# Expert attention with half-height score matmuls, a transposed output and an unrolled loop

## What was changed

- The score matmuls use 64 rows each: the head order is changed so that `kblk` holds 8 heads of the upper 64 features and 8 of the lower, and each half gives 256 columns in a bank of its own (8 matmuls per tile in place of 4).
- The output is made transposed (features by row): the values are now the weights and `pt` the data, and the sums come from four more matmuls with a block of ones. The transpose of the output and its ScalarE copy are gone.
- The value bias is folded into the output bias, which is added in the last expert's rounds; the gates are turned there too.
- One DMA loads the weights of all experts; the keys are spread by 8 strided DMAs per expert; for the first expert VectorE writes the blocks with a mask.
- The value projection is first stored in `v_sb` by ScalarE, and copied from there into `vblk`.
- The loop is unrolled, the choice of experts is cut in three parts that stand behind the first three score tiles on VectorE, and the pipeline is one tile shorter (output projection of n-3).

```diff
-                            for b in range(BT):
-                                at = t % NT * 128 + b * NQ
-                                mm = nc.tensor.matmul(s_ps[t % 2][b * NQ:(b + 1) * NQ, :], qt[:, at:at + NQ],
-                                                      kblk[:, :, at:at + NQ], start=True, stop=True)
+                        for b in range(BT):
+                            at = t * 128 + b * NQ
+                            for s in range(2):
+                                rows = slice(64 * s, 64 * s + 64)
+                                mm = nc.tensor.matmul(s_ps[n % 2][b * NQ:(b + 1) * NQ, s, 0:HALF // 2], qt[rows, e % 2, at:at + NQ],
+                                                      S.kblk[rows, e % 2, :, at:at + NQ], start=True, stop=True)
...
-                            nc.tensor.transpose(ot_ps[:, 0:128], on[:, t % 2, :], C("ident")).then_inc(ot_ready, 1)
...
-                            for g in range(4):
-                                for b in range(BT):
-                                    mm = nc.tensor.matmul(
-                                        o_ps[b * NQ:(b + 1) * NQ, g * 36:(g + 1) * 36],
-                                        pt[:, t % 2, g, b * NQ:(b + 1) * NQ],
-                                        by_group[:, :, t % NT * BT + b, :, g], start=True, stop=True)
-                            mm.then_inc(o_ready, 1)
+                        for g in range(4):
+                            rows = slice(g * NQ, (g + 1) * NQ)
+                            for b in range(BT):
+                                nc.tensor.matmul(od_ps[rows, b * NQ:(b + 1) * NQ],
+                                                 S.vblk[:, t % NT * BT + b, g, :],
+                                                 pt[:, t % 2, g, b * NQ:(b + 1) * NQ], start=True, stop=True)
+                        for g in range(4):
+                            mm = nc.tensor.matmul(od_ps[g * NQ:(g + 1) * NQ, 128:256], C("onesblk"), pt[:, t % 2, g, :],
+                                                  start=True, stop=True)
+                        mm.then_inc(o_ready, 1)
...
-                            nc.scalar.activation(ot[:, t % 2, :], ot_ps[:, 0:128], ACT.Identity,
-                                                 bias=w_o[:, 128:129]).then_inc(ot_saved, 1)
...
-                            nc.vector.reciprocal(rsum[:, :], o[:, :, DHS]).then_inc(rsum_ready, 1)
+                        nc.vector.reciprocal(rsum[:, :], od_ps[:, 128:256]).then_inc(r_ready, 1)
...
-                nc.gpsimd.dma_start(S.w_k[:, :], dram["qkvo"][0, :, 0:129]).then_inc(S.k_in, 16)
-                nc.gpsimd.dma_start(S.w_qv[:, :], dram["qkvo"][0, :, 129:386]).then_inc(S.qv_in, 16)
-                nc.gpsimd.dma_start(S.w_next[:, :], dram["qkvo"][0, :, 386:515]).then_inc(S.next_in, 16)
+            @block.sync
+            def _(sp):
+                sp.dma_start(S.w5[:, :, :], dram["qkvo"]).then_inc(S.w5_in, 16)
...
+                    for j in range(HS // 2):
+                        rows = slice(j, 128, HS // 2)
+                        sp.dma_start(S.kblk[rows, e % 2, j, :], kt[rows, :]).then_inc(k_spread, 16)
```

More of the change, by code:

```diff
@@ L1089, in choice, with seconds @@
                                             op0=ALU.mult, op1=ALU.add))
+    def seconds(dve):
+        step = chains[0]
         select(second, rest)
@@ L1095, in choice @@
         nc.vector.tensor_tensor(gates[:, :, :], p[:, :, :], wide(row), ALU.mult).then_inc(gates_ready, 1)
-    return exponents, choice, gates_ready
+    return exponents, (shifts, firsts, seconds), gates_ready, shifted
 def ffn_stage(nc, S, dram):
@@ L1143, in _ @@
                 mm.then_inc(l_ready, 1)
-            exponents, choice, gates_ready = top_two(nc, S, "f2t", l_ps[:, :, :], gates, isb, l_ready)
+            exponents, choice, gates_ready, _ = top_two(nc, S, "f2t", l_ps[:, :, :], gates, isb, l_ready)
             UNITS = 3 * NH2
@@ L1226, in _ @@
                 multiply(0, 0)
-                choice(dve)
+                for part in choice:
+                    part(dve)
                 dve.wait_ge(gates_ready, 1)
@@ L1813, in reach, with scores @@
[L1813 to L1831, removed]
+            def scores(t):
+                return s_ps[t % 2][:, :, 0:HALF // 2].rearrange("p s (h k) -> p s h k", k=NQ)
@@ new lines, in by_pair, with piece @@
+            def by_pair(x, t):
+                return x[:, t % 2, :, :].rearrange("p (s h) k -> p s h k", s=2)
+            PIECES = {0: ("k", 0), 1: ("k", 1), 2: ("q", 0), 3: ("q", 1), 5: ("v", 0), 6: ("v", 1)}
+            BIASES = {0: ("gates", 0), 1: ("gates", 1), 2: ("vo", 0), 3: ("turn", 0), 4: ("ob", 0), 5: ("ob", 1)}
+            def piece(n):
+                e = n // NT + 1
+                if e <= LAST and n % NT in PIECES:
+                    return (*PIECES[n % NT], e)
+                return None
@@ new lines, in bias_step, with copies, value_copy @@
+            def bias_step(n):
+                return BIASES.get(n - LAST * NT)
+            SPREAD = [(j, b) for j in range(4) for b in range(BT)]
+            def copies(n):
+                m = n + 2
+                e, r = m // NT, m % NT
+                if e > LAST:
+                    return None
+                return e, r // 4, SPREAD[4 * (r % 4):4 * (r % 4) + 4]
+            def value_copy(engine, e, h, j, b):
+                rows, cols = slice(j * NQ, (j + 1) * NQ), slice(j * DHS, (j + 1) * DHS)
+                to = S.vblk[rows, :, :, cols].rearrange("p (h t b) g d -> p h t b g d", h=2, b=BT)[:, h, :, b, :, :]
+                return engine(to, v_sb[b * NQ:(b + 1) * NQ, 4 * h:4 * h + 4, j * NQ:(j + 1) * NQ]
+                              .rearrange("p t (g d) -> p t g d", g=4))
@@ L1834, in _, with first_values @@
+            def first_values(h, bank):
+                for t in range(4):
+                    at = h * HALF + t * 128
+                    mm = nc.tensor.matmul(bank[:, t * 128:(t + 1) * 128], S.xn[:, at:at + 128], w_v(0), start=True, stop=True)
+                mm.then_inc(v_ready, 1)
             @block.tensor
             def _(pe):
-                for h in range(NH2):
-                    nc.tensor.matmul(h_ps[0:NR, h, :], C("rw1"), half(S.xn, h), start=True, stop=True).then_inc(h_ready, 1)
@@ L1838, in _ @@
-                pe.wait_ge(k_in, 16)
-                for h in range(NH2):
-                    nc.tensor.matmul(k_ps[:, h, :], w_k[:, 0:128], half(S.xn, h), start=True, stop=True).then_inc(k_ready, 1)
+                for t in range(NT):
+                    mm = nc.tensor.transpose(s_ps[1][:, t // 4, t % 4 * 128:(t % 4 + 1) * 128], S.xT[:, t * 128:(t + 1) * 128],
+                                             C("ident"))
+                    if t % 4 == 3:
+                        mm.then_inc(x_ready, 1)
@@ L1842, in _ @@
+                nc.tensor.matmul(s_ps[0][:, 1, :], w_k(0), half(S.xn, 1), start=True, stop=True).then_inc(k_ready, 1)
+                pe.wait_ge(x_saved, 2)
+                first_values(0, s_ps[1][:, 1, :])
             @block.scalar
@@ L1859, in experts_stage @@
[L1859 to L1875, removed]
+                                  relu=True, within=(inner, block), ready=h_saved, banks=(to_ps, yg_ps))
@@ L1877, in _ @@
+            exponents, (shifts, firsts, seconds), gates_ready, logits_read = top_two(
+                nc, S, "e5t", l_ps, gates, lambda n, s: isb("t_" + n, s), l_ready,
+                bias=C("rb2").unsqueeze(1).to_broadcast([128, NT, EXPERTS]))
             @block.sync
             def _(sp):
[L1879 to L1882, removed]
-                        spread_keys(sp, e, h)
+                for e in range(1, EXPERTS):
+                    sp.wait_ge(k_saved, 2 * e + 2)
+                    if e >= 2:
+                        sp.wait_ge(s_ready, NT * (e - 1))
+                    for j in range(HS // 2):
+                        rows = slice(j, 128, HS // 2)
+                        sp.dma_start(S.kblk[rows, e % 2, j, :], kt[rows, :]).then_inc(k_spread, 16)
@@ L1992, in _ @@
-                pe.wait_ge(k_saved, NH2)
-                for t in range(NT):
-                    nc.tensor.transpose(k_ps[:, t // 4, t % 4 * 128:(t % 4 + 1) * 128], S.xT[:, t * 128:(t + 1) * 128],
-                                        C("ident")).then_inc(x_ready, 1)
+                pe.wait_ge(q_saved, 1)
+                nc.tensor.matmul(s_ps[1][:, 0, :], w_q(0), half(S.xn, 1), start=True, stop=True).then_inc(q_ready, 1)
                 pe.wait_ge(hn_ready, NH2)
+                first_values(1, g_ps)
@@ L2000, in _, with project @@
                 mm.then_inc(l_ready, 1)
-                rounds(-1)
-                with pe.Fori(0, EXPERTS - 2) as e:
-                    rounds(e)
-                rounds(EXPERTS - 2)
-                rounds(EXPERTS - 1)
+                def project(what, h, e):
+                    if what == "v":
+                        for t in range(4):
+                            at = h * HALF + t * 128
```

(239 more changed lines are left out.)

307 lines of the change are left out of this document (77 added, 230 removed), and 2 rows, old and new, of the table NEG.

## The program it belongs to

```python
h = x @ rW1.T + rb1
...
probs = jax.nn.softmax(relu(layernorm(h)) @ rW2.T + rb2, axis=-1)
tp, ti = jax.lax.top_k(probs, 2)          # gates: the two best, normalised, else 0
...
def expert_step(acc, params):
    qw, qb_, kw, kb_, vw, vb_, ow, ob_, g = params
    q = (x @ qw.T + qb_).reshape(B, S, H, Dh).transpose(0, 2, 1, 3)
    k = (x @ kw.T + kb_).reshape(B, S, H, Dh).transpose(0, 2, 1, 3)
    v = (x @ vw.T + vb_).reshape(B, S, H, Dh).transpose(0, 2, 1, 3)
    scores = jnp.einsum('bhqd,bhkd->bhqk', q, k) * scale
    p = jax.nn.softmax(scores, axis=-1)
    o = jnp.einsum('bhqk,bhkd->bhqd', p, v)
    o = o.transpose(0, 2, 1, 3).reshape(B, S, E) @ ow.T + ob_
    return (acc + o * g[..., None], None)
```

## Where the time went without the edit

| | before |
|---|---|
| median of 3 runs | 845.41 us (837.3 to 853.86) |
| profiled execution, its own time | 846.91 us |
| span of the profile | 845.2 us |
| TensorE busy | 722.7 us (86%) |
| VectorE busy | 473.2 us (56%) |
| ScalarE busy | 388.4 us (46%) |
| first score matmul of the expert stage | at 615.1 us of the span |

### Profiler output for the unedited kernel

The page is one execution under the profiler, slowest core; times in us unless marked ns, Lnnn a source line. Parts: engine busy times, 40 slices in busy tenths (PEclk is TensorE's granted clock), DMA queues, the critical chain, the costliest instruction groups (busy, mean ns, idle before and its releaser), DMA issues. The chain is left out here.

```text
span 845.2 us, 16879 instructions
## 1 busy us (share of the span) xinstructions
PE 722.7 (86%) x6024; PEld 440.5 (52%) x6024; DVE 473.2 (56%) x1234; ACT 388.4 (46%) x961; POOL 103.7 (12%) x126
## 2 busy tenths in 40 slices
PE   4689998899988509999996876797779999999997
PEld 1356663767766305566563532782345555555554
DVE  3979852365653204444434326753387878787876
ACT  4558863245545403221222235004446767676764
POOL 0223330021221000000000000760000000000000
PEclk9859999999999758999999567899899999999999
DMA  7900000000000691001100000000011111111110
GB/s 234 320 34 2 2 2 1 1 1 1 1 1 0 136 209 54 27 27 46 33 0 0 2 1 1 1 1 13 14 25 26 27 33 30 30 23 31 30 23 27
DMA packets 9876, 31.10 MB, mean 37 GB/s; under 512 B 3041, under 2 KB 5217, under 8 KB 9185
## 3 DMA queue, kind: packets, MB, share of 16 engines
q1 hardware_dynamic: 8704, 21.57, 9.5%
q10 hardware_dynamic: 226, 6.77, 3.6%
q0 software_dynamic: 896, 2.11, 0.9%
HBM read 25.72 MB, written 0.52 MB: 31 GB/s over the span
## 5 line engine op out<-in xcount | busy, mean ns | idle before, releaser
L1191 ACT ACTIVATE f2b_sil<-f2b_g_ps 128x512 f32<-128x512 f32 (+1 forms) x48 | 28.6, 595 | 116.3 <-PE f2b_u_ps L1171 116.3
L1212 DVE TENSOR_TENSOR f2b_hid<-f2b_sil,f2b_u_ps 128x512 f32<-128x512 f32 (+1 forms) x48 | 32.9, 686 | 75.6 <-ACT f2b_sil L1191 75.6
L1170 PE MATMUL f2b_g_ps<-f_xr,f_gu_w 128*128 128x512 f32 (+1 forms) x96 | 50.7, 610 | 22.1 <-DMA f_down_w<-in_down 21.0
L1920 PE MATMUL e5d_s_ps<-kblk,e5d_qt 128*32 128x512 f32 x512 | 68.2, 605 | 0.2 <-DMA kblk<-e_kt 0.2
L2083 DVE TENSOR_REDUCE e5d_nmax<-e5d_s_ps 128x16 f32<-128x512 f32 x64 | 44.2, 691 | 42.4 <-PE e5d_s_ps L1920 41.7
L2029 ACT ACTIVATE e5d_p<-e5d_p 128x512 f32<-128x512 f32 x64 | 40.3, 630 | 33.1 <-DVE e5d_p L2086 33.1
L1171 PE MATMUL f2b_u_ps<-f_xr,f_gu_w 128*128 128x512 f32 (+1 forms) x96 | 49.9, 602 | 0.0
L1963 PE MATMUL e5d_t_o_ps<-vblk,e5d_pt 128*32 128x36 f32 x2048 | 47.1, 247 | 0.3 <-ACT e5d_pt L2051 0.2
L1179 PEld LDWEIGHTS f2b_d_ps<-f_down_w,f2b_hid 128*128 128x128 f32 (+1 forms) x384 | 44.1, 191 | 4.0 <-issue 4.0
L2086 DVE TENSOR_TENSOR e5d_p<-e5d_s_ps,e5d_nmax 128x512 f32<-128x512 f32 x64 | 44.3, 692 | 3.3
L1947 PEld LDWEIGHTS e5d_ot_y_ps<-e5d_w_o,e5d_ot 128*128 128x128 f32 x128 | 20.2, 189 | 46.9 <-issue 46.2
(11 more groups left out here) (395 smaller groups left out, 1494.4 us busy)
## 6 DMA issues: line engine op xcount, KB each, us to landing
wd<-in_wd SPq DMA_DIRECT2D x1, 5120.0 KB, 35.5
kblk<-e_kt SPq DMA_DIRECT2D x256, 16.0 KB
ytm<-in_y_tm ACTq DMA_DIRECT2D x1, 3492.0 KB, 36.4
yT<-in_y_t ACTq DMA_DIRECT2D x1, 3084.0 KB
f_gu_w<-in_gate_up SPq DMA_DIRECT2D x8, 352.0 KB, 2.9
ytm<-in_y_tm SPq DMA_DIRECT2D x1, 2619.0 KB, 24.1
f_down_w<-in_down SPq DMA_DIRECT2D x8, 192.0 KB, 2.9
wts<-in_wts SPq DMA_DIRECT2D x1, 1433.0 KB, 11.0
```

Source lines behind the costliest of these rows:

```text
L1170: nc.tensor.matmul(g_ps[u % 2][0:m, :], gu_w[:, k, c * 128:c * 128 + m], x, start=True, stop=True)
L1920: mm = nc.tensor.matmul(s_ps[t % 2][b * NQ:(b + 1) * NQ, :], qt[:, at:at + NQ], kblk[:, :, at:at + NQ], start=True, stop=True)
```

## Expected

TensorE was taken to bound the expert attention: per tile -0.53, -0.27, +0.26 and +0.32 make about -0.22 us, 14 us over 64 tiles; with 4 us less at the start, 827 us was predicted, range 806 to 848.

## On the chip

Run time went up by 2.6%.

The changed kernel takes 862.83 us (median of 10 runs, 856.23 to 868.34) against 841.98 us for the kernel before in the same comparison (10 runs, 835.66 to 853.86): ratio 1.0261, 95% interval 1.0213 to 1.0309. It is slower by 2.6%.

A forecast was written before the change was run, and what follows sets the result against it.

The forecast's parts named there:

- The step that failed: Expert attention: VectorE, 2.6 us busy per tile, stays under the new 3.3 us, with TensorE setting the pace.
- TensorE's term: Expert attention, TensorE's time per tile: about 0.22 us less, 14 us over 64 tiles.
- the scores: TensorE, each tile: two 64-row halves of 256 columns side by side need 0.53 us, not 1.06: minus 0.53.
- The output with its sums: TensorE, each tile: sums by the ones block add 0.26 us; 32 output passes at 0.033 us each add 0.32.
- The turn: TensorE, each tile: the turn of the output goes, with its ScalarE copy: minus 0.27 us.
- The rival that I named: Scores: row halves do not overlap, 0.53 us stays per tile, 34 us, about 861 us; slower by over 2%: 0.10.
- The start: Start of the expert attention: waits behind the gates, such as the 2.86 us, go: minus 4 us.

The follow-up runs named there:

- e5d_t_o_ps: Not a run: buffer in the changed kernel's trace, written by the output matmuls and their sums; that kernel took 862.83 us, ratio 1.0261.
- e5d_pt: Not a run: buffer in the changed kernel's trace, the data of the output matmuls and their sums; that kernel took 862.83 us, ratio 1.0261.
- e5d_y_g_ps: Not a run: buffer in the changed kernel's trace, written by the output and query projections; that kernel took 862.83 us, ratio 1.0261.
- e5d_on: Not a run: buffer in the changed kernel's trace, the divided output read by the output projection; that kernel took 862.83 us, ratio 1.0261.

## Afterwards

### Why the prediction was wrong

**The main cause, which the prediction did not count.** Making the output transposed spreads the softmax sums over the feature rows, so the reciprocal on VectorE works on 128 columns per tile in place of 16: 955 ns against 248 ns. In the changed kernel it stands in a loop with TensorE: output and sums of a tile, reciprocal, multiply, output projection, key, query or value projection, output and sums of the next tile, 3.77 us in all, where TensorE alone would need 3.51 us for such a round. With the reciprocal replaced by a copy of the same shape (289 ns) the kernel took 836.9 us, in place of 862.8, and 0.7% less than the kernel before; the wide reciprocal alone, put into the kernel before, took that from 839.6 to 862.1 us, by other waits for VectorE.

**The step that failed** is the sentence "VectorE, 2.6 us busy per tile, stays under the new 3.3 us", from which it followed that TensorE's own work sets the time of a tile. It has two faults. The busy time was carried over unchanged, though the diff shows the reciprocal's shape change from one column per head to `od_ps[:, 128:256]`; with the 0.71 us that this adds it would have been 3.3 against 3.3 (measured: 3.26 us of VectorE's time in a round). And a mean busy time below the other engine's doesn't show that an operation is off the path: with the output projection merely moved one tile later, and the reciprocal as long as ever (949 ns), the kernel took 839.3 us, a ratio of 1.002 to the kernel before. The changed kernel had cut the distance from the scores to the output projection from four tiles to three, and put the projections of the next expert between the output projection and the next output. The copy and the later projection together gave a mean round of 3.29 us, against 3.32 and 3.37 for each alone and 3.67 for neither, so in the changed kernel it is one wait, which needs both the long reciprocal and the short distance. What the order of the projections adds to it was not tried.

The Trainium skill, "VectorE: DVE Perf Modes", section "First, the fixed hardware budget", says that the reciprocal runs as an iterative divide with a repeat count of 8, where an add needs one slice of the pipe. The traces agree in kind: 955 ns at 128 columns and 555 ns at 64 make 6.3 ns per column ((955 - 555) / 64), while a multiply of the same 128 columns takes 292 ns in all.

**TensorE's term, mis-sized.** I counted 0.22 us less of TensorE's time per tile; it came to 0.14, by my estimate still 9 us over 64 tiles. Rounds without a projection went from 2.78 us to 2.65 us (with the copy in place of the reciprocal, where TensorE does not wait in these rounds), and over eight rounds, with projections in, from 3.44 us ((2 x 2.78 + 4.57 + 3.64) / 4) to 3.30 us ((6 x 3.51 + 2 x 2.65) / 8): 0.14 us. Term by term, start to start: the scores fell from 1.00 to 0.59 us, 0.41 and not 0.53. The output with its sums rose from 0.66 to 1.05 us, 0.39 where I had 0.58: the 32 passes into one column group after another took 0.62 us, and no more than before. The turn gave 0.21, not 0.27; the rest was lost between the output projection and what follows it, 0.42 us from start to start in the rounds without a projection, where it had been 0.32.

**The rival that I named.** The strongest way to slower was that the two row halves would not overlap, at 861 us. The time came out close to that number by luck, by another road: a tile's 16 passes of 256 columns took 0.66 us where the 8 of 512 had taken 1.06, so they do overlap. The Trainium skill, "TensorEngine Tiling (Array Packing)", section "Key Properties", says that tiles operate independently and may run in parallel; these durations agree. A right number for a wrong reason would have misled whoever tried to mend it.

**The start.** I counted 4 us less, since the waits behind the gates would go. It took 4.8 us more: from the write of `xn` to the scores of the fifth tile 41.8 us against 37.0. The waits moved. The timeline of TensorE in the changed kernel (start us, us, in brackets the wait):
```profile
623.42 0.80 PE L2026 MATMUL e5d_t_o_ps<-e5d_pt,vblk 128*32 128x32 f32 x29 [2.15 <-DVE vblk L1834]
...
628.49 0.79 PE L1996 MATMUL e5d_y_g_ps<-w,e5d_on 128*128 128x128 f32 x2 [1.76 <-DVE e5d_on L2167]
629.08 1.91 PE L1938 MATMUL e5d_y_g_ps<-xn,w 128*128 128x512 f32 x2
```
The choice of experts now stands on VectorE between the first tiles, and the copies of the first values and the first division wait behind it. The granted clock fell as well; busy times by stretch in the changed kernel (PEclk, the granted clock, is the third figure from the right):
```profile
625.00:630.00 5.00, 3.23 (x24) 1.44 (x22) 4.64 (x15) 1.66 (x4) 0.00 (x0) 0.50 0.08 25
630.00:635.00 5.00, 5.00 (x64) 2.57 (x62) 2.19 (x7) 2.38 (x5) 0.00 (x0) 0.55 0.00 0
```
At 0.50 of full speed, the lower level of 1.2 GHz, the query projection L1938 took 1.91 us, and 1.12 us at 620.15, where the clock of the stretch was 0.93; TensorE had stood still for 1.76 us just before. In the kernel before both stretches had 1.00. With the output projection one tile later, the same stretch took 38.4 us, and with the copy as well 38.0, but with the copy alone 40.7: most of the 4.8 us comes back once TensorE no longer asks so early for the first divided output. How the 4.8 us divide between waits and clock wasn't tried.

### What to carry to other kernels

When a layout change moves an operand from rows to columns, go through every operation that reads it and count its elements anew: a sum repeated for each feature costs as much to invert as that many different ones. Then write down the loop through both engines, from the write of a single buffer back to its next write, with everything that the program order puts between: where that loop is longer than either engine's own work, it is the round, whatever the mean busy times say. If a long operation can't be shortened, one more tile of distance in front of its consumer can hide it; here that was worth nearly as much as removing it (a mean round of 3.37 against 3.32 us).

### What the hardware showed unexpectedly

The time of VectorE's reciprocal grows with the number of columns: 248 ns at 16, 555 at 64, 955 at 128, out of PSUM; a copy of 128 columns takes 289 ns.

By the records, TensorE's passes into different column groups don't wait for each other in the order of the program. All 32 passes of the output (L2026) stand ahead of the sums (L2030), four matmuls in a row in each column group, yet in the changed kernel's timeline sums start before the last of the output:
```profile
701.90 0.31 PE L2030 MATMUL e5d_t_o_ps<-e5d_pt,const 128*32 128x128 f32 x3
701.92 0.26 PE L2026 MATMUL e5d_t_o_ps<-e5d_pt,vblk 128*32 128x32 f32 x3
```
The 32 passes need 0.62 us from their start to that of the sums, 19 ns each, where at the rate of a 128-column pass (0.13 us) I had counted 33 ns for 32 columns in a row in one group. The last five of them in this round do start 31 to 32 ns apart (from 701.859 us on); it is the overlap between the groups that brings the mean down to 19.
